# Softmax attention: order of scores, maxima and weighted sums on TensorE regrouped into phases of four steps, with six buffers for exponentials

## The diff under test

The order is regrouped: within a pair TensorE runs the scores (with two maxima a step) of four, four and three steps, then the weighted sums of as many, two steps behind; the last pair goes in groups of 2, 2, 2, 2 and 3. Four maxima instead of eight are done ahead of the first step. The transposed maxima of the next pair follow the second group's sums, and the transposed results precede the first group's. The exponentials have six buffers instead of four; the two new ones take the place in SBUF of the value weights `wvl`, which now are loaded in every turn of the batch loop, after the attention of the batch element before, and not once. TensorE waits for that load before the product `kv`.

```diff
--- before.py
+++ after.py
@@ -98,10 +98,12 @@
 NMU = 2 * NT + len(MAX_SELF)
 MBANKS = 3
 MAXES = NMU * HB
-ERING = 4
-AHEAD = 8
-ROW_AFTER = (4, 6)
-BEHIND = 4
+ERING = 6
+AHEAD = 4
+LAG = 2
+GROUPS = (4, 4, 3)
+LAST_GROUPS = (2, 2, 2, 2, 3)
+ROW_GROUP = 1
 LATER = 2
 
 
@@ -115,58 +117,47 @@
 
 
 FIRST_PARTS = [("v", 1, 4), ("qc1", 0, 4), ("q1", 0, 4), ("k1", 0, 4),
-               ("qf0", 0, 4), ("qf0", 1, 4), ("qf1", 0, 3), ("qf1", 1, 3)]
+               ("qf0", 0, 3), ("qf0", 1, 3), ("qf1", 0, 2), ("qf1", 1, 2)]
 PARTS = {"v": 2, "qf0": 2, "qf1": 2, "qf2": 2, "qf3": 2, "kf2": 2}
 
 
 def heads_order():
 
 
-    maxima = []
-    for p in range(PAIRS):
-        maxima += [("max", p, m) for m in range(MAXES)]
-    for p in range(PAIRS):
-        at = maxima.index(("max", p, MAXES - 1)) + 1 + (ROW_AFTER[p % 2] if p + 1 < PAIRS else 0)
-        maxima.insert(at, ("row", p, 0))
-
-    def take(count, border=False):
-        taken = []
-        while maxima and (count or maxima[0][0] == "row") and (border or maxima[0] != ("row", PAIRS - 1, 0)):
-            count -= maxima[0][0] == "max"
-            taken.append(maxima.pop(0))
+    maxima = [("max", p, m) for p in range(PAIRS) for m in range(MAXES)]
+
+    def take(count):
+        taken = maxima[:count]
+        del maxima[:count]
         return taken
+
+    def issued():
+        return PAIRS * MAXES - len(maxima)
 
     order = []
     for name, part, count in FIRST_PARTS:
         order += take(count)
         order.append(("part", name, part))
-    order += take(MAXES + AHEAD - sum(count for _, _, count in FIRST_PARTS))
-    turns, late = [], []
-    steps = PAIRS * NU
-    for k in range(0, steps + BEHIND, 2):
-        weighed = late + [m for m in (k - BEHIND, k - BEHIND + 1) if m >= 0]
-        late = []
-        if turns:
-            order.append(turns.pop())
-        for m in weighed:
-            if m % NU == 0 and m and order[-1] == ("keep", m // NU - 1, 0):
-                late.append(m)
-                continue
-            order.append(("weigh", *divmod(m, NU)))
-            if m % NU == NU - 1:
-                order.append(("keep", m // NU, 0))
-                turns.append(("turn", m // NU, 0))
-        order += take(1)
-        if k < steps:
-            order.append(("exp", *divmod(k, NU)))
-        order += take(HB)
-        if k + 1 < steps:
-            order.append(("exp", *divmod(k + 1, NU)))
-        order += take(1, True)
-        order += [("weigh", *divmod(m, NU)) for m in late]
-        late = []
-    assert not maxima
-    return order + [("part", "qf2", 0)] + turns + [("part", "qf2", 1)]
+    order += take(MAXES + AHEAD - issued())
+    order.append(("row", 0, 0))
+    steps, begun, weighed = PAIRS * NU, 0, 0
+    for p in range(PAIRS):
+        for g, size in enumerate(GROUPS if p + 1 < PAIRS else LAST_GROUPS):
+            weighed += size
+            while begun < min(weighed + LAG, steps):
+                order += take(1)
+                order.append(("exp", *divmod(begun, NU)))
+                order += take(1)
+                begun += 1
+            if g == 0 and p:
+                order.append(("turn", p - 1, 0))
+            order += [("weigh", *divmod(m, NU)) for m in range(weighed - size, weighed)]
+            if g == ROW_GROUP and p + 1 < PAIRS:
+                assert issued() >= (p + 2) * MAXES
+                order.append(("row", p + 1, 0))
+        order.append(("keep", p, 0))
+    assert not maxima and begun == steps and weighed == steps
+    return order + [("part", "qf2", 0), ("turn", PAIRS - 1, 0), ("part", "qf2", 1)]
 
 
 ORDER = heads_order()
@@ -281,7 +272,7 @@
         with nc.sbuf_tensor("big_c", [P, 4 * LR], F32) as big_c:
             pass
         vca = sb("vca", [P, NTC, XH, VW])
-        es = sb("es", [P, ERING, HB * BANK])
+        es = [sb(f"es{i}", [P, HB * BANK]) for i in range(4)]
         big_a = sb("big_a", [P, NPAIR * T])
         with nc.sbuf_tensor("big_b", [P, NT * LR], F32) as big_b:
             pass
@@ -296,6 +287,10 @@
 
         wqf = sb("wqf", [P, KC, LR])
         wkf = sb("wkf", [P, KC, LR])
+        with nc.sbuf_tensor("es4", [P, HB * BANK], F32) as es4, nc.sbuf_tensor("es5", [P, HB * BANK], F32) as es5:
+            pass
+        es += [es4, es5]
+        assert len(es) == ERING
         wvl = sb("wvl", [P, KC, LR])
         wo = sb("wo", [P, NPAIR, C])
         wp_s = sb("wp_s", [P, KC, C])
@@ -408,6 +403,7 @@
         s_st = {n: sem(f"s_st_{n}") for n in STAGED}
         s_cross = [sem(f"s_cross{i}") for i in range(SLOTS)]
         s_self = [sem(f"s_self{i}") for i in range(SLOTS)]
+        s_wl = sem("s_wl")
         s_near = sem("s_near")
         s_nearc = sem("s_nearc")
         s_ring = sem("s_ring")
@@ -443,7 +439,7 @@
 
         block = ctx.enter_context(nc.Block())
         WJ = NPAIR // 2
-        LOADS = 31
+        LOADS = 30
         SEL_DMA = 4 * NQ
         xs_flat = xs.rearrange("t r c -> (t r c)").rearrange("(p n) -> p n", p=P)
         blank = x1[:].rearrange("p i c -> p (i c)")[:, 0:BLANKS * CR]
@@ -482,7 +478,6 @@
             const(iota[:], iota_d)
             const(number[:], number_d)
             const(r_s[:, 0, 0:P], mask_qk)
-            const(wvl[:], wv_l.rearrange("(k p) r -> p k r", p=P))
             wo_v = w_out.rearrange("(g s a a2 p) c -> s a a2 p g c", g=2, s=2, a=2, a2=2)
             for s in range(2):
                 for a in range(2):
@@ -582,6 +577,9 @@
 
             with sp.Fori(0, nb) as b:
                 following = sp.snap((b + 1) % nb)
+                sp.wait_ge(s_av, cur(b, NEXP, 0))
+                sp.sem_inc(s_pace, 1)
+                sp.dma_start(wvl[:], wv_l.rearrange("(k p) r -> p k r", p=P)).then_inc(s_wl, 16)
                 store(b, "kc0")
                 sp.wait_ge(s_xb, cur(b, 2, 1))
                 sp.sem_inc(s_pace, 1)
@@ -674,7 +672,7 @@
                     pool.wait_ge(s_exp, cur(b, NEXP, k + 1))
                     pool.sem_inc(s_past, 1)
                     for j, col in EXP_SELF[n]:
-                        block = es[:, k % ERING, :].rearrange("p (a c) -> p a c", a=HB)[:, :, col:col + P]
+                        block = es[k % ERING][:].rearrange("p (a c) -> p a c", a=HB)[:, :, col:col + P]
                         last = nc.gpsimd.affine_select(block, block, [[0, HB], [1, P]], ALU.is_ge, 0.0, base=0,
                                                        channel_multiplier=-1)
                     last.then_inc(s_cut, 1)
@@ -835,7 +833,7 @@
                     pe.wait_ge(s_keep, cur(b, PAIRS, p))
                 if p == 0 and n == 0:
                     pe.wait_ge(s_red, cur(b, NRED, LAST_IN_Z))
-                e, own = es[:, (p * NU + n) % ERING], n < NSELF
+                e, own = es[(p * NU + n) % ERING], n < NSELF
                 if own:
                     pe.wait_ge(s_cut, cur(b, PAIRS * NSELF, p * NSELF + n + 1))
                 else:
@@ -988,6 +986,7 @@
                 job(b, "bc1", spread(1))
                 pe.wait_ge(s_ctx, (b + 1) * 16)
                 job(b, "kc0", kcprod(0))
+                pe.wait_ge(s_wl, (b + 1) * 16)
                 job(b, "kv", kvprod, act="g1")
                 job(b, "bc2", spread(2))
                 job(b, "bc3", spread(3))
@@ -1218,7 +1217,7 @@
                     w, k = E_COLS[n], p * NU + n
                     act.wait_ge(s_sc, cur(b, NEXP, k + 1))
                     act.wait_ge(s_av, cur(b, NEXP, k + 1 - ERING))
-                    nc.scalar.activation(es[:, k % ERING, :].rearrange("p (a c) -> p a c", a=HB)[:, :, 0:w],
+                    nc.scalar.activation(es[k % ERING][:].rearrange("p (a c) -> p a c", a=HB)[:, :, 0:w],
                                          eslot[k % 2][:].rearrange("p (a c) -> p a c", a=HB)[:, :, 0:w],
                                          ACT.Exp, scale=SCALE).then_inc(s_exp, 1)
```

## What the kernel has to compute

```python
q, k, v = heads(x @ Wq + bq), heads(x @ Wk + bk), heads(x @ Wv + bv)
att = where(causal, einsum('bhqd,bhkd->bhqk', q, k) * scale, -inf)      # 512 x 512
y = einsum('bhqk,bhkd->bhqd', softmax(att), v)
attc = einsum('bhqd,bhkd->bhqk', qc, kc) * scale                        # 512 x 1024
y = y + einsum('bhqk,bhkd->bhqd', softmax(attc), vc)
y = y.transpose(0, 2, 1, 3).reshape(B, T, C) @ Wp + bp
```

## Where the time went without the edit

| | before |
|---|---|
| time, median of 3 | 2242.07 us (2241.52 to 2242.15) |
| span of the profiled execution | 2240.8 us |
| TensorE matmuls busy | 2155.1 us, 96% |
| TensorE weight loads busy (overlap the matmuls) | 1349.3 us, 60% |
| VectorE busy | 1364.8 us, 61% |
| ScalarE busy | 1100.7 us, 49% |
| VectorE reductions of maxima (cross 1024, self 512) | 636.0 and 235.7 us |
| ScalarE exponentials, 704 | 665.0 us |
| TensorE clock granted | full but for one of 40 slices |

### Its profile

The page is one execution under the profiler, slowest core; times in us unless marked ns, Lnnn a source line. Parts: engine busy times, 40 slices in busy tenths (PEclk is TensorE's granted clock), DMA queues, the critical chain, the costliest instruction groups (busy, mean ns, idle before and its releaser), DMA issues. The chain is left out here.

```text
span 2240.8 us, 51067 instructions
## 1 busy us (share of the span) xinstructions
PE 2155.1 (96%) x16290; PEld 1349.3 (60%) x16291; DVE 1364.8 (61%) x3905; ACT 1100.7 (49%) x1680; POOL 367.4 (16%) x628
## 2 busy tenths in 40 slices
PE   8999999999999999999999999999999999799998
PEld 4555555556455555555555555565556455599997
DVE  2588358844784468645883588358844785354454
ACT  1267525761477237722774267525762477233332
POOL 1011111111111111111111111111111111122222
PEclk9999999999999999999999999999999999899999
DMA  7440035102610162005400450035102610755553
GB/s 239 158 167 25 1 110 204 47 2 86 226 49 2 65 224 72 2 11 208 141 2 11 153 173 25 1 108 204 48 2 86 226 49 1 245 186 179 177 182 110
DMA packets 115762, 235.74 MB, mean 105 GB/s; under 512 B 19614, under 2 KB 42655, under 8 KB 113344
## 3 DMA queue, kind: packets, MB, share of 16 engines
q1 hardware_dynamic: 112112, 224.23, 29.9%
q0 software_dynamic: 3408, 8.41, 1.0%
HBM read 154.04 MB, written 73.17 MB: 101 GB/s over the span
## 5 line engine op out<-in xcount | busy, mean ns | idle before, releaser
L1221 ACT ACTIVATE es<-ps 128x1024 f32<-128x1024 f32 (+1 forms) x704 | 665.0, 984 | 241.4 <-PE ps L826 178.7
L1432 DVE TENSOR_REDUCE craw<-ps 128x1 f32<-128x512 f32 x1024 | 636.0, 683 | 95.7 <-PE ps L790 93.9
L790 PE MATMUL ps<-hk,hq 64*128 64x512 f32 x1024 | 382.6, 449 | 13.3 <-DVE craw L1428 5.6
L824 PE MATMUL ps<-hq,hk 64*128 64x512 f32 x1024 | 323.1, 436 | 2.2 <-ACT es L1221 2.2
L826 PE MATMUL ps<-mrow,minus 64*128 64x512 f32 x1024 | 285.6, 390 | 0.0
L1428 DVE CUSTOM_DVE_ANT_0 ps<-ps,causal 128x512 f32<-128x512 f32 (+3 forms) x512 | 235.7, 519 | 74.7 <-PE ps L787 74.3
L790 PEld LDWEIGHTS ps<-hk,hq 64*128 64x128 f32 x1024 | 173.8, 184 | 177.3 <-DVE craw L1432 119.1
L856 PE MATMUL ps<-es,vca 128*17 128x256 f32 x4096 | 276.7, 382 | 1.1
L678 POOL TENSOR_SCALAR_AFFINE_SELECT es<-es 128x256 f32<-128x256 f32 x256 | 99.0, 406 | 619.6 <-ACT es L1221 619.4
L1751 ACT ACTIVATE hT<-ph,b1s 128x128 f32<-128x128 f32 x312 | 89.0, 368 | 183.3 <-PE ph L1714 183.3
L826 PEld LDWEIGHTS ps<-mrow,minus 64*128 64x128 f32 x1024 | 165.4, 185 | 10.6
(11 more groups left out here) (210 smaller groups left out, 2833.4 us busy)
## 6 DMA issues: line engine op xcount, KB each, us to landing
w1s<-in_w1T SPq DMA_DIRECT2D x39, 1024.0 KB, 5.4
hk<-scr_kc SPq DMA_DIRECT2D x64, 512.0 KB, 5.1
scr_kc<-staged SPq DMA_DIRECT2D x16, 1024.0 KB, 4.2
scr_qc<-staged SPq DMA_DIRECT2D x32, 512.0 KB, 4.5
scr_q<-staged SPq DMA_DIRECT2D x32, 512.0 KB, 5.3
hq<-scr_qc SPq DMA_DIRECT2D x56, 256.0 KB, 4.5
hq<-scr_q SPq DMA_DIRECT2D x56, 256.0 KB, 4.2
hk<-scr_k SPq DMA_DIRECT2D x56, 256.0 KB, 4.6
```

The costliest lines, as they stand in the source:

```text
L790: last = mm(pb, hq[i][at, T + t * P:T + (t + 1) * P], hk[i][at, T + half * BANK:T + (half + 1) * BANK], start=True, stop=True)
L824: mm(pb[a], hk[i][rows[a], T + j * P:T + (j + 1) * P], hq[i][rows[a], T:2 * T], start=True, stop=False)
L1221: nc.scalar.activation(es[:, k % ERING, :].rearrange("p (a c) -> p a c", a=HB)[:, :, 0:w], eslot[k % 2][:].rearrange("p (a c) -> p a c", a ...
L1432: last = v.reduce_max(craw[p % 2][:, t, a:a + 1, 1 + half], pb, AX.X)
```

## Measured

Change in run time: +4.2%.

| | before | after |
|---|---|---|
| time, median | 2242.11 us | 2337.07 us (2335.25 to 2338.01) |
| ratio to before, 95% interval | | 1.0421 [1.0406, 1.0436] |
| span of the profiled execution | 2240.8 us | 2333.4 us |
| mean granted TensorE clock | 0.994 | 0.990 |

The change makes the kernel 4.2% slower. The instructions are the same (16290 matmuls and 3905 instructions of VectorE in both); what grew is waiting. From the page after, the groups of the reductions (`TENSOR_REDUCE` of the cross maxima, `CUSTOM_DVE_ANT_0` of the self maxima), with the idle time of the engine just before them at the end.

A forecast was written before the change was run, and what follows sets the result against it. TensorE is 96 to 100% busy with VectorE close behind; three maxima banks limit long phases. Saved alternations (50 us) were outweighed by longer pairs: +3 us a batch element, +24 us over eight, giving 2262 us, range 2215 to 2290 us.

The forecast's parts named there:

- The sum for a batch element: Per batch element: +7.5 us for steps with maxima, less 2.0, about 1 and 1.5 us, giving +3 us, +24 us over eight.
- Its term for a pair: A pair of score and sum phases in the attention: near 17.0 us, 1.55 us a step, against 16.4 us before.
- The credits set against it: Savings per batch element: 2.0 us steps without maxima, about 1 us maxima ahead of the first exponentials, 1.5 us self terms.
- The limit of VectorE: Score phase of eight maxima: three banks let the last start only when the fifth is reduced, 3.73 us; VectorE idles about 0.95 us.
- 5.93 + 0.6 us: First group of a pair: cycle of 3.73 us scores, 0.35 us turn, 1.85 us sums, plus 0.6 us from turned results and row.
- the self terms: Reductions of self maxima: slightly cheaper than assumed, -1.5 us per batch element.
- +7.5 us a batch element: Steps with maxima in a batch element: 75 instead of 73, at 1.55 against 1.49 us.
- The two steps fewer without maxima: Steps without maxima in a batch element: two fewer, -2.0 us.
- The four maxima fewer ahead of the first exponential: Start of a batch element's attention: four maxima fewer before the first exponentials, about -1 us.
- The hoped-for 3 us at the start: Value-weight load at the kernel's start: loaded later, with tens of us until its use, it may spare up to 3 us.
- The strongest way to the other side: VectorE's idle time overlaps other work, TensorE keeps most of the 50 us: about 2205 us; chance of faster 0.29.
- 0.35 us an alternation: TensorE's turns between scores and weighted sums: 0.35 us for both turns, 18 of 44 removed per batch element, 50 us over eight.

## Afterwards

### Why the prediction had the direction right and the size wrong

**The step that failed.** Forecast were 2262 us, measured 2337.07 us, outside the range of 2215 to 2290 us. The sum for a batch element came to +3 us and was +11.6 us. Its term for a pair was too small: 17.0 us forecast, 18.0 us measured. Six pairs grew by 9.68 us where 17.0 us a pair would have given 3.75 us. The credits set against it did not come either: the last pair grew by 0.81 us instead of shrinking by 2.0 us. That a phase of four steps leaves VectorE without work and then holds TensorE, and so the direction, was forecast for the right reason.

**The main cause.** The change is slower because phases of four steps let VectorE run dry while TensorE works on the weighted sums, and then hold TensorE on VectorE while it works on scores. The phase length alone is 60 us of the 95 us: with phases of 2, 2, 3, 2 and 2 steps and all else of the change kept the kernel took 2276.89 us against 2337.07 us, and the waits of TensorE's weight loads for reductions were 165 us instead of 210 us. TensorE can be ahead of VectorE by three banks of maxima and of ScalarE by two double banks of scores and no more, so work that these engines could do during 1.85 us of sums cannot be handed to them in advance. Of the rest, the place of the transposed rows and the number of maxima ahead make about 15 us, and about 19 us stay open.

**The limit of VectorE: right.** The prediction said that the eighth maximum of a phase waits until the fifth is reduced, 3.73 us after the start. In the trace of the changed kernel its scores started 3.72 us after it in the first group (445.29 to 449.01), and sums of four steps took the 1.85 us that were forecast. With all reductions cut to 128 columns the cost of long phases fell from 60 to 32 us. The 28 us are what taking VectorE's work away gives back, and not all that it costs in the changed kernel, as another limit then takes its place. The Trainium skill, "TensorEngine Tiling (Array Packing)", section "PSUM Bottleneck", says that packing the array speeds TensorE up but not the emptying of PSUM, which may then limit. The trace agrees: TensorE's weight loads ahead of the scores for maxima waited 210 us for reductions, although VectorE idled 276 us ahead of them, against 170 us before.

**The limit of ScalarE: without a term, and second in line.** The sum had no term for the two double banks of scores. The scores of the fourth step can start only when the exponentials of the second are done. In the changed kernel this is hidden behind VectorE: TensorE's weight loads for cross scores waited 11.3 us for exponentials, with long and with short phases. With all reductions cut to 128 columns the fourth step's scores still started 3.00 us after the first of a phase, and these loads waited 62.8 us in long and 28.3 us in short phases, 34.5 us more, while 32 us of the cost of long phases remained. That this wait is most of those 32 us is read from the trace and not shown; TensorE also waited 5.3 us longer there for the copied rows ahead of self scores, and no run took ScalarE's work away.

**The length of a pair: the term that was mis-sized.** Forecast were 17.0 us; in the pair from 445.29 to 463.47 us of the changed kernel's timeline it was 18.2 us, on average of six 18.0 us, against 16.4 us before. The first group took 6.70 us where the terms gave 5.93 + 0.6 us. The second took 6.85 us where they gave 5.93 + 0.3 us: six self maxima, each reduced in one piece or two with a read of the accumulator behind, and a reciprocal among them let the scores of the eighth maximum start after 4.43 us and not 3.73 us. The prediction reduced everything at 0.62 us and even credited the self terms with 1.5 us a batch element; they are the dearest place. The third took 4.63 us and not 4.26 us: the row of maxima is transposed behind the sums, ScalarE idles 1.14 us and then spends 1.14 us on the copy; TensorE waited 0.34 us for it, and the exponentials came behind it. Moving the rows ahead of the sums, with eight maxima ahead instead of four, gave 14 us back in long and 15 us in short phases.

**The credits: wrong.** Against +7.5 us a batch element stood 4.5 us of credits, so that +3 us was left; measured are +11.6 us. The two steps fewer without maxima were to save 2.0 us, but the last pair became 0.8 us longer. The four maxima fewer ahead of the first exponential were to save 1 us, but the first row, now directly ahead of the scores that need it, made TensorE wait up to 1.8 us. The 1.5 us for the self terms stood where the cost was highest. What lay outside the last seven pairs grew by 1.15 us, the first pair included.

**The new buffers and the reload: right that they cost nothing.** With them alone, in the old order, the kernel took 2243.51 us against 2243.01 us. The hoped-for 3 us at the start did not come either.

**The strongest way to the other side** was that TensorE keeps most of 50 us saved at fewer alternations. The estimate of 0.35 us an alternation is borne out as far as TensorE alone is concerned. The timeline of the kernel before in the last pair, where no maxima are left:

```profile
...
470.02 0.50 PE L824 MATMUL ps<-hq,hk 64*128 64x512 f32 x2
...
470.37 0.40 PE L826 MATMUL ps<-mrow,minus 64*128 64x512 f32 x2
...
470.60 0.40 PE L824 MATMUL ps<-hq,hk 64*128 64x512 f32 x2
...
470.83 0.40 PE L826 MATMUL ps<-mrow,minus 64*128 64x512 f32 x2
...
471.16 1.06 PE L856 MATMUL ps<-es,vca 128*17 128x256 f32 x16
...
472.15 0.50 PE L824 MATMUL ps<-hq,hk 64*128 64x512 f32 x2
...
```

Score pairs start 0.23 us apart (470.37, 470.60, 470.83), but 0.35 us pass behind the first and 0.33 us ahead of the sums, 0.22 us too much; and two stretches of sums take 2 x 0.99 us where 32 sum matmuls in one stretch took 1.85 us, 0.13 us for the second return. Together that is 0.35 us for the way there and back. The Trainium skill, "TensorEngine Tiling (Array Packing)", section "Key Properties", says that a change of the tiling mode drains TensorE. The trace agrees as far as it goes: scores here use halves of the rows and sums groups of 32 columns, and 0.35 us pass at each change there and back; that the drain is what takes them no run isolates. But TensorE's own work is not what sets the length of a phase: even with reductions of 128 columns long phases lost 32 us to short ones. About 19 us of the 95 us, which short phases with the rows ahead of the sums and eight maxima ahead still lose to the old order (2261.98 against 2243.27 us), are not explained further than that they lie, by batch element, in the pairs (+1.37 us in six) and in the last pair (+0.90 us). The exponentials run two steps ahead of the sums and not four; what that costs was not tested.

### What to carry to other kernels

When two kinds of work alternate on a busy engine and one of them feeds others through a few buffers, the longest stretch of the other kind should not exceed what those buffers hold, if the others have little time to spare (before the change VectorE idled 0.30 us in a cycle of 2.78 us): here three banks at 0.62 us, 1.9 us, less the latency of the first, against sums of 1.0 us before and 1.85 us after. Count every consumer that goes through a small ring (here VectorE with three banks and ScalarE with two), each with its dearest instruction and not its mean, before crediting a saving on the busy engine. Where one limit is taken away, the next sets the time: with reductions cut to 128 columns only 28 of 60 us came back. A small dependent step, such as the transposed row of maxima, belongs ahead of a stretch that does not need it, so that its copy is hidden.

### What was not expected of the hardware

A cross reduction took 683 ns for 512 columns, 421 ns for 256 and 289 ns for 128: about 1.03 ns a column and some 0.16 us beside it, so cutting the columns to a quarter cut its time only by 58%. The self reductions, cut to 128 columns a piece, fell only from 521 to 315 ns in the mean, with a further 0.14 us read of the accumulator behind each. Loading 1 MB of weights again in each of eight batch elements, 243.09 MB moved in all instead of 235.74 MB, did not show in the time (ratio 1.0001 [0.9992, 1.0011] in the old order).
